# A graph network layer: the z products through two weight matrices taken in turns, the unpacked row tile last

**Trace summary.** One profiled execution on the slowest core, in us unless ns is written; L12 is line 12 of the kernel. 1 busy time (PEld: TensorE's weight loads), 2 busy tenths in 40 slices (PEclk: granted clock), 3 DMA queues, 4 the chain that ended last, 5 costly groups with the idle time before them and its releaser, 6 DMA issues.

```text
span 343.4 us, 5238 instructions
## 1 busy us (share of the span) xinstructions
PE 330.8 (96%) x1691; PEld 271.1 (79%) x1691; DVE 260.1 (76%) x352; ACT 200.0 (58%) x372; POOL 212.8 (62%) x265
## 2 busy tenths in 40 slices
PE   8999999999999999999999999998899999999994
PEld 6678988788888877788878888776777778788883
DVE  5799889968636499757767776898788869945596
ACT  2946363351131168868877777778877674644731
POOL 3864599000058208969999969898554039995560
PEclk9999999999999999999999999999999999999998
DMA  7875314341332325662443311313000006576554
GB/s 280 335 254 198 125 61 171 146 174 64 121 122 71 115 86 175 204 209 65 140 153 136 122 64 61 125 67 118 0 2 1 3 0 222 207 257 245 173 182 122
DMA packets 15107, 46.17 MB, mean 134 GB/s; under 512 B 1670, under 2 KB 1802, under 8 KB 15082
## 3 DMA queue, kind: packets, MB, share of 16 engines
q1 hardware_dynamic: 14682, 45.16, 37.3%
q0 software_dynamic: 400, 0.68, 0.7%
HBM read 44.78 MB, written 1.05 MB: 133 GB/s over the span
## 4 chain that ended last, share of the span: by engine, by line
PE 76%; DVE 16%; ACT 4%; issue 2%; DMA 1%; POOL 0%; ACTq 0%; DVEq 0%
PE psum L1019 46%; PE psum L1227 19%; PE psum L1217 5%; DVE w_lo L690 3%; PE psum L1123 2%; DVE psum L738 2%; PE psum L1311 2%; DVE table L734 1%; DMA pairs<-in_x 1%; ACT w_hi L427 1%; DVE scratch L837 1%; DVE scratch L838 1%; PE psum L1282 1%; DVE parts L657 1%; DVE nfT_lo L704 1%
## 5 line engine op out<-in xcount | busy, mean ns | idle before, releaser
L738 DVE SCALAR_TENSOR_TENSOR psum<-psum,wa_row 128x1024 f32<-128x1024 f32 (+1 forms) x82 | 99.7, 1220 | 44.7 <-PE psum L1227 28.9
L1227 PE MATMUL psum<-table,hotT 128*128 x300 | 88.9, 418 | 0.0
L427 ACT CAST w_hi<-w_raw 128x1024 fp32r<-128x1024 f32 x52 | 53.9, 1049 | 36.0 <-PE psum L1019 34.9
L354 POOL TENSOR_TENSOR w_lo<-w_raw,w_hi 128x1024 fp32r<-128x1024 f32 x21 | 53.9, 2573 | 25.2 <-ACT w_hi L427 25.2
L381 POOL TENSOR_SCALAR scratch<-iota_win,bucketed 128x64 f32<-128x64 f32 x75 | 33.3, 443 | 58.2 <-ACT bucketed L484 37.7
L1227 PEld LDWEIGHTS psum<-table,hotT 128*128 128x128 f32 x300 | 51.5, 188 | 9.9 <-issue 0.6
L1019 PE MATMUL psum<-w_hi,nfT_hi 128*128 128x512 f32 x176 | 56.8, 396 | 1.0 <-ACT nfT_hi L439 0.5
L1019 PE MATMUL psum<-w_lo,nfT_hi 128*128 128x512 f32 x176 | 55.9, 391 | 0.0
L1019 PE MATMUL psum<-w_hi,nfT_lo 128*128 128x512 f32 x156 | 49.7, 391 | 0.0
L690 DVE TENSOR_TENSOR w_lo<-w_raw,w_hi 128x1024 fp32r<-128x1024 f32 x31 | 39.2, 1273 | 3.7 <-ACT w_hi L427 3.3
L564 ACT CAST hotT<-psum 64x256 fp32r<-64x256 f32 x75 | 27.4, 365 | 22.1 <-PE psum L1217 21.6
(11 more groups left out here) (201 smaller groups left out, 473.2 us busy)
## 6 DMA issues: line engine op xcount, KB each, us to landing
w_raw<-in_L_gnn_W_oo SPq DMA_DIRECT2D x16, 512.0 KB, 5.4
w_raw<-in_L_gnn_W_ho SPq DMA_DIRECT2D x16, 512.0 KB, 3.1
w_raw<-in_L_gnn_W_hh SPq DMA_DIRECT2D x16, 512.0 KB, 3.8
w_raw<-in_L_gnn_W_hn SPq DMA_DIRECT2D x16, 512.0 KB, 3.3
w_raw<-in_L_gnn_W_on SPq DMA_DIRECT2D x16, 512.0 KB, 3.3
pairs<-in_x SPq DMA_DIRECT2D x2, 512.0 KB, 3.8
w_raw<-in_x SPq DMA_DIRECT2D x2, 512.0 KB, 4.4
wa_row<-in_L_gnn_W_a POOLq DMA_DIRECT2D x1, 512.0 KB, 5.1
```

The source lines that it names most:

```text
L354: tt(slot_of(n)[1], w_raw[:, n % RAW, :], slot_of(n)[0].bitcast(F32), ALU.subtract).then_inc(lo_pool, 1)
L427: nc.scalar.copy(slot_of(n)[0], w_raw[:, n % RAW, :]).then_inc(hi_ready, 1)
L738: return nc.vector.scalar_tensor_tensor(out=z, in0=z, scalar=0.0, in1=w, op0=ALU.max, op1=ALU.mult, accum_out=to)
L1227: ins = nc.tensor.matmul(pz[b][:, h * BANK:(h + 1) * BANK], hotT[:, b, a, :], win_rows[:, h * BANK:][:, bass.ds(at, BANK)], start=(a == DS ...
```

**Timings so far.**

| what | value |
|---|---|
| time, median of 3 | 345.18 us (345.01 to 345.22) |
| the profiled execution | 345.18 us, span in the profile 343.4 us |
| granted TensorE clock, mean | 0.997 |
| TensorE busy | 330.8 us (96%) |
| VectorE busy | 260.1 us (76%) |
| GpSimd busy | 212.8 us (62%) |
| ScalarE busy | 200.0 us (58%) |
| chain that ended last | TensorE 76%, VectorE 16%, ScalarE 4%, issue 2%, DMA 1% |

**Computes.**

```python
NH, NO = (64, 192)                       # N = 256 nodes, D = 1024
h = jnp.maximum(_layernorm(x, axis=-1), 0.0)
...                                      # edge features, logits, softmax over the edges: alpha
z_f = jax.ops.segment_sum(alpha[:, None] * n_f[edge_src], edge_dst, num_segments=N)
nf2 = jnp.concatenate([n_f, z_f], axis=1)
h_new = jax.nn.relu(nf2[:NH] @ W_hn + b_hn)
o_new = jax.nn.relu(nf2[NH:] @ W_on + b_on)
return jnp.concatenate([h_new, o_new], axis=0)   # and x is added
```

**Patch.** The sixteen chunks of the second halves of `W_hn` and `W_on` are loaded, split and multiplied in turns (`W_hn` chunk 0, `W_on` chunk 0, `W_hn` chunk 1, ...); before, the eight of `W_on` came first and the eight of `W_hn` behind them. Which engine makes the low part of the first, second, ... sixteenth of them stays. Tile 1 takes its chunks 4 to 7 after all other products, one half of the columns after the other. Both folds now come ahead of that; before, the fold of `W_hn`'s sums came last, by halves. Rows 128 to 255 are now stored last, by halves, rows 0 to 63 first. The semaphore `first_complete` gives way to `packed_complete` and `rows_complete`.

```diff
-        OO_S, OO_D, HO_S, HO_D, HH, FILL, ON_Z, HN_Z = 0, 8, 16, 24, 32, 48, 64, 72
+        OO_S, OO_D, HO_S, HO_D, HH, FILL, Z = 0, 8, 16, 24, 32, 48, 64
         SLOTS = 80
-        rows_of = {OO_S: (w_oo, 0), OO_D: (w_oo, 1), HO_S: (w_ho, 0), HO_D: (w_ho, 1), ON_Z: (w_on, 1), HN_Z: (w_hn, 1)}
+        rows_of = {OO_S: (w_oo, 0), OO_D: (w_oo, 1), HO_S: (w_ho, 0), HO_D: (w_ho, 1)}
         B_OO, B_HO, B_HH, B_HN, B_ON = range(5)
 
         table_slots = table[:, :, :, :, :].rearrange("p a t i d -> p (a t i) d")
@@ -219,7 +219,7 @@
         def by_pool(n):
             s, c = n // KC * KC, n % KC
             return c in {HO_D: (1, 3, 5, 7), HH: range(KC), HH + KC: range(KC), FILL: range(KC),
-                         FILL + KC: (0, 1, 2, 3, 4, 6, 7), ON_Z: (1, 3, 5, 7), HN_Z: (1, 3, 5)}.get(s, ())
+                         FILL + KC: (0, 1, 2, 3, 4, 6, 7), Z: (1, 3, 5, 7), Z + KC: (1, 3, 5)}.get(s, ())
 
         def low_taken(n):
             if by_pool(n):
@@ -254,9 +254,10 @@
                     from_ = w_hh[2 * two * P:(2 * two + 2) * P, half * BANK:(half + 1) * BANK].rearrange("(k p) d -> p k d", k=2)
                     sp.dma_start(w_raw[:, n % RAW, :].rearrange("p (k d) -> p k d", k=2), from_).then_inc(w_in[n % RAW], 16)
                     return
-                if FILL <= n < ON_Z:
-                    c, of_o = divmod(n - FILL, 2)
-                    w, half = (w_on if of_o else w_hn), 0
+                if FILL <= n < SLOTS:
+                    half, m = divmod(n - FILL, 2 * KC)
+                    c, of_o = divmod(m, 2)
+                    w = w_on if of_o else w_hn
                 elif n < SLOTS:
                     w, half = rows_of[n - c]
                 else:
@@ -266,13 +267,13 @@
             for n in range(SLOTS + NT):
                 weights(n)
             sp.wait_ge(out_ready, 1)
-            sp.dma_start(out[P:N, :], out_sb[:, 1, :]).then_inc(out_saved, 16)
+            sp.dma_start(out[0:n_first, :], out_sb[0:n_first, 0, :]).then_inc(out_saved, 16)
             sp.wait_ge(out_ready, 2)
             sp.dma_start(out[n_first:P, :], out_sb[n_first:P, 0, :]).then_inc(out_saved, 16)
             for h in range(HALVES):
                 cols = slice(h * BANK, (h + 1) * BANK)
                 sp.wait_ge(out_ready, 3 + h)
-                sp.dma_start(out[0:n_first, cols], out_sb[0:n_first, 0, cols]).then_inc(out_saved, 16)
+                sp.dma_start(out[P:N, cols], out_sb[:, 1, cols]).then_inc(out_saved, 16)
             sp.wait_ge(out_saved, 64)
 
         @block.gpsimd
@@ -395,8 +396,8 @@
                     low_part(low_after[t])
             low_part(FILL + KC - 1)
             low_parts(FILL + KC)
-            low_parts(ON_Z)
-            low_parts(HN_Z)
+            low_parts(Z)
+            low_parts(Z + KC)
 
         @block.scalar
         def _(act):
@@ -617,27 +618,26 @@
                 nc.scalar.activation(over_sums[:, c, :], ident[:, :], ACT.Copy, scale=small[:, 4, c:c + 1]).then_inc(over_ready, 1)
 
             over_sum(0)
-            high_part(ON_Z)
+            high_part(Z)
             over_sum(1)
             for c in range(1, 4):
-                high_part(ON_Z + c)
+                high_part(Z + c)
             act.wait_ge(alphaT_done, 1)
             nc.scalar.copy(alphaT.rearrange("p c n -> p (c n)"), psum[:, 4, :]).then_inc(alphaT_ready, 1)
             for k in range(4):
-                high_part(ON_Z + 4 + k)
+                high_part(Z + 4 + k)
                 act.wait_ge(z_done, k + 1)
                 two = slice(2 * k, 2 * k + 2)
                 nc.scalar.copy(packed[:, two, 0:4:3, :], z_tile(k, 0)).then_inc(z_hi, 1)
                 nc.scalar.copy(z1[:, two, 0, :], z_tile(k, 1)).then_inc(z_hi, 1)
-            high_parts(HN_Z)
+            high_parts(Z + KC)
 
             def fold_out(complete, bank, rows, cols):
                 own_rows = slice(WIN - rows.start, P - rows.start)
                 act.wait_ge(*complete)
                 nc.scalar.copy(fold[own_rows, cols], psum2(bank)[rows, cols]).then_inc(folded, 1)
-            fold_out((chunk_used, ON_Z + KC), 0, slice(0, WIN), slice(0, D))
-            fold_out((first_complete, 1), 2, slice(WIN, P), slice(0, BANK))
-            fold_out((chunk_used, HN_Z + KC), 2, slice(WIN, P), slice(BANK, D))
+            fold_out((packed_complete, 1), 2, slice(WIN, P), slice(0, D))
+            fold_out((packed_complete, 2), 0, slice(0, WIN), slice(0, D))
 
         @block.vector
         def _(dve):
@@ -963,33 +963,37 @@
                 own(nc.vector.tensor_scalar(small[:, 3, c:c + 1], small[:, 2, c:c + 1], 0.5, None, ALU.max))
                 nc.vector.reciprocal(small[:, 4, c:c + 1], small[:, 3, c:c + 1]).then_inc(sum_inverse, 1)
             for c in range(3):
-                low_part(ON_Z + c)
+                low_part(Z + c)
             for k in range(4):
                 if k >= 2:
-                    low_part(ON_Z + 2 * k)
+                    low_part(Z + 2 * k)
                 dve.wait_ge(z_hi, 2 * (k + 1))
                 two = slice(2 * k, 2 * k + 2)
                 nc.vector.tensor_tensor(packed[:, two, 1:3, :], z_tile(k, 0), packed[:, two, 0:4:3, :].bitcast(F32), ALU.subtract)
                 nc.vector.tensor_tensor(z1[:, two, 1, :], z_tile(k, 1), z1[:, two, 0, :].bitcast(F32),
                                         ALU.subtract).then_inc(z_lo, 1)
-            low_parts(HN_Z)
+            low_parts(Z + KC)
 
             for t in range(NT):
                 n = SLOTS + t
                 dve.wait_ge(w_in[n % RAW], 16 * (n // RAW + 1))
-            dve.wait_ge(chunk_used, ON_Z + KC)
-            nc.vector.scalar_tensor_tensor(out=out_sb[:, 1, :], in0=psum2(6), scalar=0.0, in1=w_raw[:, (SLOTS + 1) % RAW, :],
-                                           op0=ALU.max, op1=ALU.add).then_inc(out_ready, 1)
-            x0 = w_raw[:, SLOTS % RAW, :]
-
-            def folded_out(n, bank, rows, cols):
+            x0, x1 = (w_raw[:, (SLOTS + t) % RAW, :] for t in range(NT))
+
+            def folded_out(n, bank, rows):
                 dve.wait_ge(folded, n)
-                own(nc.vector.tensor_tensor(folded_sum[rows, cols], psum2(bank)[rows, cols], fold[rows, cols], ALU.add))
-                nc.vector.scalar_tensor_tensor(out=out_sb[rows, 0, cols], in0=folded_sum[rows, cols], scalar=0.0,
-                                               in1=x0[rows, cols], op0=ALU.max, op1=ALU.add).then_inc(out_ready, 1)
-            folded_out(1, 0, slice(WIN, P), slice(0, D))
-            folded_out(2, 2, slice(0, WIN), slice(0, BANK))
-            folded_out(3, 2, slice(0, WIN), slice(BANK, D))
+                own(nc.vector.tensor_tensor(folded_sum[rows, :], psum2(bank)[rows, :], fold[rows, :], ALU.add))
+                nc.vector.scalar_tensor_tensor(out=out_sb[rows, 0, :], in0=folded_sum[rows, :], scalar=0.0,
+                                               in1=x0[rows, :], op0=ALU.max, op1=ALU.add).then_inc(out_ready, 1)
+
+            def rows_out(h):
+                cols = slice(h * BANK, (h + 1) * BANK)
+                dve.wait_ge(rows_complete, h + 1)
+                nc.vector.scalar_tensor_tensor(out=out_sb[:, 1, cols], in0=psum[:, 6 + h, :], scalar=0.0, in1=x1[:, cols],
+                                               op0=ALU.max, op1=ALU.add).then_inc(out_ready, 1)
+            folded_out(1, 2, slice(0, WIN))
+            folded_out(2, 0, slice(WIN, P))
+            rows_out(0)
+            rows_out(1)
 
         @block.tensor
         def _(pe):
@@ -1316,26 +1320,29 @@
             z1_rows = split_rows(lambda c: z1[:, c, 0, :], lambda c: z1[:, c, 1, :])
             z_of(0)
             z_of(1)
+
+            apart = KC // 2
             for c in range(KC):
+                n = Z + 2 * c
                 if c % 2 == 0:
                     pe.wait_ge(z_lo, c // 2 + 1)
-                pe.wait_ge(*low_taken(ON_Z + c))
-                add(ON_Z + c, c, 0, packed_rows(1))
-                add(ON_Z + c, c, 6, z1_rows).then_inc(chunk_used, 1)
+                pe.wait_ge(*low_taken(n))
+                add(n, c, 2, packed_rows(0)).then_inc(packed_complete if c == KC - 1 else chunk_used, 1)
+                n += 1
+                pe.wait_ge(*low_taken(n))
+                ins = add(n, c, 0, packed_rows(1))
+                if c < apart:
+                    ins = add(n, c, 6, z1_rows)
+                if c < KC - 1:
+                    ins.then_inc(chunk_used, 1)
+                else:
+                    ins.then_inc(packed_complete, 1)
                 if c in (0, 2):
                     z_of(2 + c // 2)
-            apart = KC // 2
-            for c in range(KC - apart):
-                pe.wait_ge(*low_taken(HN_Z + c))
-                add(HN_Z + c, c, 2, packed_rows(0)).then_inc(chunk_used, 1)
             for h in range(HALVES):
-                for c in range(KC - apart, KC):
-                    pe.wait_ge(*low_taken(HN_Z + c))
```

(16 more changed lines are left out.)

**Estimate beforehand.** The prediction took the kernel as bound by TensorE's number of matmuls and a serial end behind them. Terms: +4.2 (TensorE later) - 1.3 (shorter end) + 0.35 (larger store) + 0.2 (folds) = +3.4 us, so 348.5 us, range 346.8 to 349.8.

**Effect.** New time over old: 1.0136, so slower.

| kernel | time, median | span of the profiled execution |
|---|---|---|
| before | 345.10 us (344.85 to 345.22) | 343.4 us |
| changed | 349.82 us (349.51 to 349.98) | 348.2 us |

The ratio is 1.0136, 95% interval 1.012 to 1.0152: the change makes the kernel 4.7 us slower. The forecast was 348.5 us; the measured time lies at the upper edge of its range (349.8 us).

A forecast was written before the change was run, and what follows sets the result against it.

The forecast's parts named there:

- The number of matmuls stays, the order decides.: From 309 us TensorE never waits; the change keeps the matmul count but not their order, which decides when weights are ready.
- ScalarE gets the fourth block 2.7 us later, and the split of the last eight chunks with it.: Last stage: 12 matmuls come ahead of z's fourth block; VectorE's last low part ends at about 336.7 us, not 333.99.
- TensorE ends 4.2 us later.: Behind the last low part come 28 matmuls, 6.4 us: TensorE ends at about 343.1, not 338.73; 4.4 later, 4.2 counted.
- The end gets 0.75 us shorter.: Behind TensorE: 1.3 us of engine steps leave the chain; against it 0.35 for the larger last store, 0.2 for folds.
- The strongest other side: the conversions catch up, 344.4 us.: Conversions catch up during the longer first stage, TensorE never waits: 344.4 us; chance of faster 0.06.

**Why the prediction was right in direction, and short by 1.3 us.**

The main cause of the 4.7 us: TensorE waits for the low parts of the last eight weight chunks. ScalarE makes their high parts only behind its copy of the fourth block of z, and the change puts 12 more matmuls ahead of that block; two engines that hold each other up then make the low parts at a pace that doesn't catch up before the new order needs them. With both last blocks of z moved ahead and nothing else altered, the changed kernel took 345.22 us in place of 349.82, which is the time of the kernel before.

- **"The number of matmuls stays, the order decides."** Right. The changed kernel with both blocks early has as many matmuls as the changed one, and is 4.6 us faster.
- **"ScalarE gets the fourth block 2.7 us later, and the split of the last eight chunks with it."** Right. The copy of the block moved from 319.97 to 322.99 us; 0.32 of that lies ahead of this stage (its first matmul of z is at 306.32 in place of 306.00), which leaves 2.70. The last low part moved from 333.99 to 336.92. With only the fourth block moved ahead by 14 matmuls the time fell to 346.69 us.
- **"TensorE ends 4.2 us later."** Too small by 0.5. From its first z matmul to its last it took 37.39 us in place of 32.71, so 4.68. The forecast added 28 matmuls of 0.229 us, 6.4 us, to the time of the last low part, which gave 4.4 us, and took 4.2 for no stated reason. From the last low part to the end of TensorE it took 6.79 us: the last matmul's record is 0.39 us long, not 0.229 (the 338.73 it was set against includes that), and the rest, about 0.2, is the start of TensorE after its wait.
- **"The end gets 0.75 us shorter."** This is the failed term: 0.20 was measured (343.71 to 348.2 is 4.49 us; 338.71 to 343.4 is 4.69). The chain of engine steps was sized well: VectorE's last step ended 0.81 us behind TensorE in place of 2.05, so 1.24 saved, against 1.1 forecast (1.3 less 0.2 for the folds). The store was not: I gave 0.35 us for its doubled size, and from VectorE's last step to the end of the span it took 3.68 us in place of 2.64, 1.04 more. Its size was not the reason. VectorE does the folds of 64 rows with four steps of 1.22 us while TensorE makes the halves; the first half, complete at 340.95 where the second is at 343.71, is taken up by VectorE only at 343.23 and stored just ahead of the second, and both stores and the second fold's run together. In the changed kernel with both last blocks of z moved ahead, leaving out the folds' adds (rows 0 to 127 then lack one half of their sum) let the last 256 KB store end 2.4 us behind VectorE's last step in place of 3.7, and the time fell from 345.22 to 343.53 us. The Trainium skill, "DMA: Bandwidth & Descriptors", section on the anatomy of one DMA, gives a fixed part of about 2.0 us and 436 GB/s for a DMA on the software path, hence an estimate of 2.6 us for 256 KB. The lone store agrees roughly, with 2.4 on the hardware queue; the 3.7 us of the crowded one are beyond it.
- **"The strongest other side: the conversions catch up, 344.4 us."** They do not. Even where they do, because both blocks of z are moved ahead, the time is 345.2: the new end, which was to save 0.75 us, saves 0.2 us in the changed kernel and nothing there (4.73 us from TensorE's last matmul to the end of the span, against 4.69 in the kernel before).
- **What the prediction did not see.** It named TensorE and the serial end as the limits of the kernel before, and not VectorE. With the fourth block made ten matmuls later in the kernel before, 347.21 us were measured in place of 345.19: TensorE ended 0.37 us later, VectorE 2.1, as its seven output steps stand behind the last low part in one queue. VectorE had no more than a few tenths of slack in the kernel before either.

Sum by the traces: +4.68 for TensorE, -0.20 for the end, +0.32 from ahead of the stage, so 4.80 between the spans (343.4 and 348.2) and 4.72 between the medians. That the 0.32 us ahead of the stage is chance between profiled executions is not shown by a run of its own, but likely: the first matmul of z lay between 306.05 and 306.44 us in the profiled executions of the six further runs, one of which, at 306.19, has the code of the kernel before up to there.

**What to carry to other kernels.**

When a producer block is placed "after chunk c", count the matmuls ahead of it, not the chunks: the line `if c in (0, 2)` was not touched here, and its block moved by 2.7 us because the body of the loop had grown. Then follow the in-order queues behind that block to the moment its last product is due, on each engine that shares a queue with it. And a shortened end is worth what the stores leave of it: check whether the last transfer will start alone.

**What the runs showed of the hardware.**

VectorE and GpSimd took turns rather than working side by side on the subtraction of two tensors in SBUF. In the changed kernel GpSimd's ends at 328.08, VectorE's at 329.17 (1.09 us behind), GpSimd's next at 331.40 (2.23 behind that), VectorE's next at 332.48 (1.08 behind): 3.3 us for two chunks, where VectorE alone made two in 2.35. That is about the sum of what each takes by itself (GpSimd 2.35 us at 306.59, while VectorE was idle, and VectorE 1.2). The Trainium skill, "SBUF — State Buffer", section "Who interferes with whom", says that a VectorE instruction with two SBUF inputs contends with a GpSimd instruction that reads SBUF, and calls the port pair they share an exclusive lock. The ends in this trace agree, and the changed kernel with all low parts of the last eight chunks made by VectorE, 346.59 us in place of 349.82, shows the price: the two engines together were slower than VectorE by itself.

In a run with the chunks in turns but tile 1 not set apart and the old folds and stores (350.53 us), TensorE stood for 2.02 us, up to 327.99, and at about 329.3 the granted clock fell to about half of full speed, the lower level of 1.2 GHz. The changed kernel, whose matmuls stood three times for about 1 us, kept it at 1.00 through this stage. Stretches of that run (length, busy time and count of TensorE, weight loads, VectorE, ScalarE, GpSimd; granted clock, DMA share, GB/s):

```profile
326.00:329.00 3.00, 1.01 (x5) 0.86 (x5) 2.71 (x2) 3.00 (x5) 3.00 (x2) 1.00 0.58 180
329.00:331.00 2.00, 2.00 (x7) 1.46 (x5) 2.00 (x1) 1.04 (x2) 2.00 (x1) 0.57 0.98 330
331.00:333.00 2.00, 2.00 (x7) 1.40 (x6) 2.00 (x2) 1.05 (x1) 2.00 (x2) 0.58 0.76 250
333.00:335.00 2.00, 1.86 (x9) 1.22 (x8) 2.00 (x1) 0.00 (x0) 1.50 (x1) 1.00 0.50 199
```

It cost little there, because TensorE would have waited for low parts in the same stretch: the chain that ended last runs through GpSimd's low parts from 325.39 to 334.51 us and only then through TensorE, which ended at 343.14 us, where 342.9 was worked out from the low parts alone.
